# A macaron block on one core: the inner recurrent layer's input in halves of a tile, and a new deal of the feed-forward matmuls

## The edit

The inner layer's input is made for halves of a tile: `in2` becomes two stages of 32 steps, `LAG` becomes 44, and `zb[1]` holds one half per bank. The second half's read-out and transpose still go over all 128 tokens, the projections over 64. The last scan's slot goes from 1115 to 1083. The second feed-forward of tile 13 goes through the "a" columns of the window that carries tile 12 in its "b" columns; tiles 14 and 15 follow, and the last window of 27 jobs falls away. The deal counts units (a down matmul is two), allows at most `MOST` = 5 in a slot, may draw products ahead of a down matmul, and places VectorE's multiplies and gathers by a table of durations. The reciprocals for the gates are made in 4 pieces per tile instead of 8. The positions of the small operations within a window are set anew. The core of the diff:

```diff
-LAG = STEPS + 12
+PARTS = 2
+PART = STEPS // PARTS
+LAG = PART + 12
...
+LAST_SPAN = (11, 66)
...
-ROOM = 5.2
-TAKEN = {8: 2, 10: 2.5, 11: 2, 15: 1.6, 21: 2, 23: 2.5, 24: 2, 27: 1.6, 36: 2, 39: 1.2, 43: 2, 46: 1.2}
-DVE_BUSY = (13, 15, 25, 27, 39, 51)
+MOST, ROOM = 5, 4.9
+VECTOR_FREE, VECTOR_FRONT, VECTOR_ROOM = 169, 245, 412
+PASSES = dict(turned=1.2, project_v=2, project_u=2, project_b=0.6, read_out=1.6, logits=0.5)
+VECTOR_NS = dict(stats_x=210, moments_x=110, normed=250, y=220, stats_y=210, moments_y=110, x=220, stats=210,
+                 moments=110, low=210, top_logit=90, total=90, inv_total=90, top_probs=90, top_index=180,
+                 inv_pair=80, inverse=230)
+MULTIPLY_NS, GATHER_NS = 200, 275
...
+INNER_PASSES = dict(turned=1.8, project_v=1.8, project_u=1.8, project_b=0.6, read_out=1.8)
+REACH = 7
+EARLY = 3
...
-PIECES = 8
...
+PIECES = 4
...
+AT_IN2 = (
+    dict(read_out=95, y=95, stats_y=96, moments_y=97, rstd_y=98, normed=105, turned=107, affine=109,
+            project_v=111, project_b=112, project_u=112, gate_tanh=114, gate0=115, inverse0=116, inverse1=135),
+    dict(read_out=159, y=159, biased=161, stats_y=161, moments_y=162, rstd_y=163, normed=169, turned=172,
+            affine=173, project_v=175, project_b=177, project_u=177, gate_tanh=178, gate0=179, inverse0=180,
+            inverse1=186))
+AT_JOIN = dict(read_out=119, x=121)
...
+        def inner(win, k):
+            for part in range(PARTS):
+                for d in (0, -1):
+                    if win.active(d, TILES):
+                        yield part, k - d * HALVES, d
+        def behind(win, k):
+            for d in (-1, -2):
+                if win.active(d, TILES):
+                    yield k - (d + 1) * HALVES, d
+        COUNT = dict(a=TILES + 1, b=TILES - 1)
+        def tile_in(h, i):
+            if h == "a":
+                return ("a", i) if i < TILES else ("b", TILES - 3)
+            return "b", i if i < TILES - 3 else i + 1
+        def column(kind, tile):
+            if kind == "a" or tile < TILES - 3:
+                return kind, tile
+            return ("a", TILES) if tile == TILES - 3 else ("b", tile - 1)
+        def pair_of(h, i):
+            return i - 1 if h == "a" else i + 3
+        def z_of(l, d, t):
+            bank, at = (zb[0][d % 2], t) if l == 0 else (zb[1][t // PART], t % PART)
+            return bank[:, SEQS * at:SEQS * (at + 1)]
...
+            return SECOND_SPAN if n == 0 else SPAN if n + 1 < TILES else LAST_SPAN
+        tables = (IN1, AT_IN1), (JOIN, AT_JOIN), (FFN_IN, AT_FFN["a"]), (FFN_IN, AT_FFN["b"]), *zip(IN2, AT_IN2)
+        taken = [0.0] * STEPS
+        vector = [[0, 0] for _ in range(STEPS)]
+        for stage_steps, at in tables:
+            for step, passes in (INNER_PASSES if stage_steps in IN2 else PASSES).items():
+                if step in at:
+                    taken[at[step] // 2 % STEPS] += passes
+            for step in stage_steps["dve"] + (["low"] if "low" in at else []):
+                vector[at[step] // 2 % STEPS][at[step] % 2] += VECTOR_NS[step.rstrip("01234567")]
+        filled, made = {}, {}
+        def silu_slot(slots):
+            return max(slots) + (0 if slots.count(max(slots)) <= EARLY else 1)
         def deal(n):
             first, end = span_of(n)
-            room = [ROOM - TAKEN.get(slot % STEPS, 0) for slot in range(first, end + STEPS)]
+            room = [ROOM - taken[slot % STEPS] for slot in range(first, end + STEPS)]
             if n == 0:
                 room[:START - first] = [much + SECOND_ROOM for much in room[:START - first]]
             share = 10 * JOBS / sum(room[:end - first])
-            slots, slot, left = [], 0, room[0] * share
-            while len(slots) < 10 * (JOBS + BEHIND):
-                while left < 0.5:
-                    slot += 1
-                    left += room[slot] * share
-                slots.append(n * STEPS + first + slot)
-                left -= 1
-            return slots
+            todo = [(j, u) for j in range(JOBS + BEHIND) for u in range(10) if u not in (1, 3)]
+            dealt, slot, left, begun = {}, n * STEPS + first, room[0] * share, False
+            def size(unit):
+                return 2 if unit[1] < 4 else 1
+            def real(unit):
+                return unit[0] >= BEHIND if unit[1] < 4 else unit[0] < JOBS
+            def free(unit):
+                if n < 1 or not real(unit) or unit[1] in range(5, 10):
+                    return True
+                chunk = n * JOBS + unit[0] - (2 if unit[1] == 4 else BEHIND)
+                return chunk not in made or slot >= made[chunk] + (2 if begun else 3)
+            def fits(unit):
+                return slot < START or not real(unit) or filled.get(slot, taken[slot % STEPS]) + size(unit) <= MOST
+            while todo:
+                product = next((unit for unit in todo if unit[1] > 3), todo[0])
+                if free(todo[0]) and left >= size(todo[0]) - 0.5 and (fits(todo[0]) or left > 4):
+                    unit = todo.pop(0)
+                elif left >= 0.5 and todo[0][1] < 4 and product[1] > 3 and fits(product) and free(product):
+                    unit = product
+                    todo.remove(unit)
+                else:
+                    slot, begun = slot + 1, False
+                    left += room[slot - n * STEPS - first] * share
+                    continue
+                if real(unit):
+                    filled[slot] = filled.get(slot, taken[slot % STEPS]) + size(unit)
+                    begun = True
+                    if unit[1] == 9:
+                        made[n * JOBS + unit[0]] = silu_slot([dealt.get((unit[0], u), slot) for u in range(4, 10)])
+                dealt[unit] = slot
+                left -= size(unit)
+            return dealt
...
+            busy = {}
+            def over(slot, half=0, more=0):
+                work = busy.get(slot, vector[slot % STEPS])
+                front, rest = work[0] + (0 if half else more), work[1] + (more if half else 0)
+                return max(0, max(VECTOR_FREE, front) + rest - VECTOR_ROOM, front - VECTOR_FRONT)
+            def put(places, ns):
+                slot, half = min(places, key=lambda place: over(*place, ns) - over(place[0]))
+                busy.setdefault(slot, list(vector[slot % STEPS]))[half] += ns
+                return 2 * slot + half
...
+                        multiplies[h].setdefault(put([(at + m, 1 - m)], MULTIPLY_NS), []).append((n, j))
+                        downs[h].setdefault(2 * slots[j + BEHIND, 2 * m], []).append((n, j))
...
+                        at = put([(s, half) for s in range(slot, max(end, slot + 1)) for half in (0, 1)], GATHER_NS)
+                        gathers[h].setdefault(at, []).append((n, j))
...
-            return 0 <= n <= TILES or n == TILES + 1 and e < FFNS // 2 + 1
+            return 0 <= n <= TILES
...
-            return [(h, d) for h, d in (("a", w + 1), ("b", w - 3)) if win.active(d, TILES)]
+            return [(h, d) for h, d in (("a", w + 1), ("b", w - 3)) if win.active(d, COUNT[h])]
...
+                if l == 0:
+                    bank, tokens, seen = zb[0][win.parity(d)], slice(0, TOK), TOK
+                else:
+                    bank, tokens, seen = zb[1][part], rows_of(part), rows_of(part).stop
+                n = tokens.stop - tokens.start
...
-                    pe.transpose(bank[:, 3 * TOK:4 * TOK], xn[l][:], ident[:]).then_inc(stg.sem["pe"], 1)
+                    pe.transpose(bank[:, 3 * TOK:3 * TOK + seen], xn[l][0:seen, :], ident[0:seen, 0:seen])\
+                      .then_inc(stg.sem["pe"], 1)
...
-                    pe.matmul(bank[:, 0:TOK], wi[:, l, P:2 * P], xaT[l][:], start=True, stop=False,
+                    pe.matmul(bank[:, 0:n], wi[:, l, P:2 * P], xaT[l][:, tokens], start=True, stop=False,
...
+                    steps = (part + 1) * PART
+                    if l == 0 and part == PARTS - 1:
+                        pe.wait_ge(ffn_in["b"].sem["act"], ffn_in["b"].past(win, "act", "logits_copied", d - 1))
+                    pe.wait_ge(h_ready[l], win.count(STEPS, d, steps, l))
                     first = place(win.tile(d) * STEPS + l * LAG, l)
                     for n, (slot, w) in enumerate(((HI, 0), (HI, 1), (LO, 0))):
-                        mm = pe.matmul(zb[1][q][:, 2 * TOK:3 * TOK], hist[:, first + slot:first + STEPS * STATE:SLOTS],
+                        mm = pe.matmul(zb[1][part][0:SEQS * steps, 2 * TOK:3 * TOK],
+                                       hist[:, first + slot:first + steps * STATE:SLOTS],
...
-                    for j, w, on, branch, passes in products_at(win, k):
-                        gate_or_up(win, on, w, j, branch, passes)
+                    for j, w, on, branch, passes, begun in products_at(win, k):
+                        if begun:
+                            gate_or_up(win, on, w, j, branch, passes)
...
                             down(win, on, w, j, h)
```

(112 more changed lines are left out.)

145 lines of the change are left out of this document (73 added, 72 removed).

## The computation

```python
def _layer(x, g, b, W_in, b_in, W_h, b_h, W_out, b_out):
    x_n = layernorm(x) * g + b
    uv = x_n @ W_in.T + b_in                     # u and v: 128 wide each
    def step(h, uv_t):                           # scan over 1024 steps
        u_t, v_t = uv_t
        gate = sigmoid(u_t)
        cand = tanh(v_t + h @ W_h.T + b_h)
        h_new = gate * cand + (1.0 - gate) * h
        return h_new, h_new @ W_out.T + b_out
    return x + scan(step, 0, uv)

def attn(x): return _layer(_layer(x, ...layer 0), ...layer 1)

def ffn(x):                                      # E = 8 experts, hidden 352
    shared = (silu(x @ sg.T) * (x @ su.T)) @ sd.T
    probs = softmax(x @ gate_w.T)                # two best experts per token
    routed = sum over all e of comb[:, e] * (silu(x @ gw[e].T) * (x @ uw[e].T)) @ dw[e].T
    return shared + routed

x = x + 0.5 * ffn(layernorm(x))                  # x: 2 sequences, 1024 steps, 128 wide, fp32
x = x + attn(layernorm(x))
x = x + 0.5 * ffn(layernorm(x))
```

## Baseline

| what | before |
|---|---|
| median of 3 runs | 958.25 us (957.58 to 958.72) |
| profiled execution | 957.81 us, span 956.0 us |
| TensorE (PE) busy | 905.3 us, 95% |
| VectorE (DVE) busy | 797.5 us, 83% |
| ScalarE (ACT) busy | 499.0 us, 52% |
| GpSimd (POOL) busy | 245.3 us, 26% |
| chain that ended last | PE 79%, DVE 9%, issue 5%, ACT 4% |

### Profiler output for the unedited kernel

The page is one execution under the profiler, slowest core; times in us unless marked ns, Lnnn a source line. Parts: engine busy times, 40 slices in busy tenths (PEclk is TensorE's granted clock), DMA queues, the critical chain, the costliest instruction groups (busy, mean ns, idle before and its releaser), DMA issues.

```text
span 956.0 us, 35313 instructions
## 1 busy us (share of the span) xinstructions
PE 905.3 (95%) x11742; PEld 752.2 (79%) x11742; DVE 797.5 (83%) x5026; ACT 499.0 (52%) x2898; POOL 245.3 (26%) x630
## 2 busy tenths in 40 slices
PE   5779999999999999999999999999999999999987
PEld 5567778888888888888888888888888878887776
DVE  5577778889899989899999999898989898876654
ACT  5323446465555556565656565555555554544333
POOL 4232121413132322323141413132322311111110
PEclk9899999999999999999999999999999999999999
DMA  7000000000000000000000000000000000000000
GB/s 224 29 2 4 3 5 2 5 2 3 9 2 8 3 8 3 8 3 8 3 8 3 8 3 3 7 3 8 3 8 3 5 3 5 3 5 1 4 2 7
DMA packets 12582, 10.16 MB, mean 11 GB/s; under 512 B 2064, under 2 KB 11632, under 8 KB 12400
## 3 DMA queue, kind: packets, MB, share of 16 engines
q1 hardware_dynamic: 12400, 7.89, 2.9%
HBM read 6.84 MB, written 1.05 MB: 8 GB/s over the span
## 4 chain that ended last, share of the span: by engine, by line
PE 79%; DVE 9%; issue 5%; ACT 4%; DMA 1%; SPq 1%; POOL 0%; DVEq 0%
PE gu L1056 33%; PE zb L1102 23%; PE dn L1080 21%; DVE hist L929 5%; ACT feed L713 3%; DVE hidden L881 1%; DVE feed L960 1%; PE zb L983 1%; PE zb L986 1%; PE zb L1004 1%; DMA w<-expert_up 1%; DMA out<-acc_b 1%; ACT silu L719 0%; DVE acc_a L899 0%; DVE acc_b L899 0%
## 5 line engine op out<-in xcount | busy, mean ns | idle before, releaser
L713 ACT ACTIVATE feed<-zb 128x4 f32<-128x4 f32 x2048 | 286.7, 178 | 410.4 <-PE zb L1102 405.4
L1056 PE MATMUL gu<-xs,w_hi 128*128 128x256 f16 (+3 forms) x2160 | 423.3, 269 | 13.0 <-DVE hidden L881 7.1
L929 DVE TENSOR_TENSOR_SCAN hist<-coef,feed 128x24 f16<-128x24 f32 x2048 | 322.6, 195 | 79.0 <-ACT feed L713 47.1
L1102 PEld LDWEIGHTS zb<-hist,wh_hi 128*128 128x128 f16 x4096 | 257.8, 96 | 144.3 <-DVE hist L929 101.6
L1102 PE MATMUL zb<-hist,wh_hi 128*128 128x2 f16 x4096 | 341.3, 170 | 22.8 <-DVE hist L929 14.3
L1080 PE MATMUL dn<-wd,hidden 128*128 128x128 f32 (+1 forms) x1974 | 358.4, 283 | 0.3
L1056 PE MATMUL gu<-xs,w_lo 128*128 128x256 f16 (+3 forms) x1080 | 287.4, 269 | 0.0
L1080 PEld LDWEIGHTS dn<-wd,hidden 128*128 128x128 f32 (+1 forms) x1974 | 280.0, 191 | 5.6 <-DVE hidden L881 0.7
L1102 PE MATMUL zb<-hist,wh_lo 128*128 128x2 f16 x2048 | 272.2, 164 | 0.0
L881 DVE SCALAR_TENSOR_TENSOR hidden<-gu,silu 128x128 f32<-128x128 f32 (+1 forms) x864 | 236.6, 274 | 18.9 <-ACT silu L719 17.4
L960 DVE TENSOR_TENSOR feed<-hist 128x16 f32<-128x16 f16 (+1 forms) x1099 | 200.4, 182 | 39.9 <-DVE hist L929 0.9
(11 more groups left out here) (128 smaller groups left out, 563.2 us busy)
## 6 DMA issues: line engine op xcount, KB each, us to landing
w<-expert_gate SPq DMA_DIRECT2D x3, 352.0 KB, 6.5
w<-expert_up SPq DMA_DIRECT2D x3, 352.0 KB, 6.9
x<-x SPq DMA_DIRECT2D x32, 32.0 KB, 2.1
wd<-expert_down SPq DMA_DIRECT2D x4, 256.0 KB, 6.8
out<-acc_b SPq DMA_DIRECT2D x32, 32.0 KB, 1.8
wd<-expert_down SPq DMA_DIRECT2D x2, 192.0 KB, 7.5
w<-expert_gate SPq DMA_DIRECT2D x2, 176.0 KB, 7.0
w<-expert_up SPq DMA_DIRECT2D x2, 176.0 KB, 6.4
```

Of the source, the lines that this page charges most:

```text
L713: act.activation(c_slots, z.unsqueeze(2).to_broadcast([P, SEQS, 2]), ACT.Tanh, scale=1.0 / Z_SCALE).then_inc(c_ready[l], 1)
L929: dve.tensor_tensor_scan(out=hist[:, place(g, l):place(g, l) + STATE], data0=at_step(coef[l][d % 2], t), data1=feed[g % 2][:, l].rearrange ...
L1056: mm = pe.matmul(dst, part[g][:, r], src[:, low, c], start=(g == 0 and p == 0), stop=(p == last), skip_group_check=True)
L1102: mm = pe.matmul(z, wh16[w][:, l, :], hist[:, place(g - 1, l) + slot:place(g - 1, l) + STATE:SLOTS], start=False, stop=(n == 2), skip_grou ...
```

## A guess before measuring

The prediction took TensorE to bound the kernel in the middle, with a thinner end. Its terms summed as 958 - 24 - 5 + 10 + 3 - 6 = 936 us, 8 times in 10 between 918 and 950.

## Timing with the edit

Change in run time: -2.2%.

The changed kernel takes 936.64 us, median of 4 runs (935.67 to 939.17), against 958.49 us; the ratio is 0.978, 95% interval 0.976 to 0.980. The profiled execution has a span of 933.9 us, 22.1 us less than the 956.0 us of before.

A forecast was written before the change was run, and what follows sets the result against it.

The forecast's parts named there:

- 32 slots fewer, 24 us: End stretch with only inner recurrence and one feed-forward run: last scan 32 slots earlier, about 0.75 us each, saving 24 us.
- Behind the last scan 5 us less: After the last scan: 35 us before, then tile 15's input chain (about 4 us) and a 26 us window, 5 us less.
- TensorE bounds the kernel in the middle.: Middle of the run: TensorE is the limit, busy 98.24 of 100 us, with the chain of waits staying on it.
- A second input per tile 10 us: Each tile's second read-out, transpose and three projections add 0.6 us a tile on TensorE, 10 us in all.
- 32 inner steps in full slots 3 us: The 32 inner-layer steps that move into full slots cost about 3 us more.
- the deal 6 us back: Capping a slot's matmuls and spreading VectorE's work gains 6 us from waits between recurrence steps; called the least certain term.
- each of 32 input chains late by 1.2 us: Inner layer's input chain, 12 slots twice a tile: lateness stalls the recurrence 38 us, giving 974 us; slower overall: 0.09.

## Looking back

### Why the prediction was right in its time and only partly in its reasons

**The main cause: the shorter lag lets one feed-forward window of the end be dropped.** A slot is one step of the recurrence, and a window of 64 slots carries 27 feed-forward jobs; in the changed kernel the second feed-forward of tiles 12 and 13 shares one window (the pair). With the pair taken apart and the rest of the change kept, the kernel took 949.2 us; with both it takes 936.6, before it took 958.5. So 12.6 of the 22 us are the pair's and 9 those of all the rest together. Without the pair the last scan starts 20.7 us earlier than before, but leaves 46.6 us of feed-forward behind it. The pair cuts this to 28.1 us, and pays 5.8 us for it ahead of the last scan. By the program's order the pair needs the short lag, since only then is tile 13 out of the inner layer in time to go beside tile 12; no run has the pair with the long lag. The gain needs the new deal as well: with the old manner of the deal the changed kernel took 977.3 us. No run has the new deal with the long lag, so what it would give the kernel before is open.

**32 slots fewer, 24 us.** Right: the scans of the kernel before put the slots from 1055 to the end at 0.75 us each, and that stretch became 23.8 us shorter.

**Behind the last scan 5 us less.** Right in kind, a little small: 7.2 us. The prediction put about 4 us of tile 15's input chain alone there, and 26 us for a narrow window. In the trace matmuls of tile 14 still stand on the chain until 910.5 us, the transpose comes 5.4 us behind the start of the last scan, and 22.6 us follow it.

**"TensorE bounds the kernel in the middle."** This step failed for most slots. It was read from a busy TensorE (98.24 of 100 us) and from a chain of waits that stayed on it. A busy share of pipelined matmuls does not say that the engine is full: with the old manner of the deal TensorE did the same 687 matmuls of a window in 54.04 us instead of 51.31, and was still busy for 96.74% of the time. Slots with no feed-forward at all last 0.75 us, the median slot of the middle 0.76 us, and a step with 6 matmuls beside the recurrence's is 0.03 us longer than one with 4. The Trainium skill, page "Perfetto Trace Analysis", section "Identifying the Most-Contended Engine", says that matmul busy time does not tell well how near TensorE is to its limit, and names the weight loads' busy share as one of two measures to read in its place. The trace agrees in that the two differ: 82.5% for the loads beside 98.2%. What bounds most slots is the recurrence's chain through TensorE, ScalarE and VectorE, about 0.74 us a step. In a few slots TensorE does set the length: doubling some of the input's matmuls costs 0.51 us a window, 0.34 of it in one slot in which the chain stays on TensorE.

**A second input per tile 10 us, 32 inner steps in full slots 3 us, the deal 6 us back.** The sum of the three, +7 us, stood against +3.5 us up to slot 943, of which 2.5 us were there by slot 207; the window in the middle went from 51.17 to 51.31 us. The 6 us for the deal were the worst-sized term. With the old manner of the deal the kernel took 977.3 us, 41 us more, so that the halves would have made it slower than before; this is an upper measure, since the positions of the small operations were set for the new deal. Putting only the gathers by the old rule cost 12.7 us. The deal's gain comes from keeping slots short, by where VectorE's gathers stand beside the scan and by an order that the runs did not take apart further; the cap of 5 units, which the prediction named first, showed no gain. The halves' cost was measured only by its like: transposes and read-outs done twice cost 8.5 us, where 10 us were estimated.

**Missing in the sum: 5.4 us between slots 943 and 1055.** With the pair taken apart these slots took 87.7 us, as before (87.3), and with it 92.7: the loss is the pair's. Its window can start only when tile 13 is ready, and the one of tile 14 a little later again. So slots 957 to 969 and 1031 to 1033 have no feed-forward matmul at all and their neighbours one or two, where the kernel before had three to six in most. Most of these slots still take 0.75 us, and the same 27 jobs per window are pressed into 55 slots instead of 64: of the 5.4 us, 3.6 fall into slots 971 to 1025. The clock fell to 0.50 there, but with matmuls filled in that held it at 1.00 the time stayed, 936.1 us; the slots that the full clock shortened gained 2.0 us, and the filling took as much elsewhere. The half clock was a sign of the idle stretch, not the main part of its cost.

That the total came to the predicted 936 us was in part luck: the 5.4 us that the sum left out were made up by 3.5 us less in the three terms before them and 2.2 us more behind the last scan.

**The other side: each of 32 input chains late by 1.2 us.** The prediction's strongest way to a slower kernel, with the recurrence waiting for each new half of the inner layer's input. It did not happen: the slots in which the inner layer needs a new half, 59 and 27 of a window, last 0.78 and 0.82 us. With the old deal ScalarE's gate values and VectorE's reciprocals do stand on the chain of waits, with 2% and 1% of the span.

### What to carry to other kernels

Where a recurrence runs step by step beside other work, take the length of a step with nothing beside it first, here 0.75 us, and count steps. In these runs work that fitted under it cost almost nothing (a step with two more matmuls lasted 0.03 us longer in the median), and work in a slot whose chain already stayed on TensorE lengthened it (by 0.34 us). A shorter lag pays only if the work that ran beside the lost steps is removed or moves elsewhere: see what is left behind the last step. And when a total comes out as forecast, compare the terms by stretches of the same program positions before the reasons are believed.

### What the runs showed of the hardware

Slots with the recurrence alone take 0.75 us with TensorE at 0.50 of its clock, and the same slots with three unused matmuls of 256 columns in each take 0.74 to 0.77 us at 1.00. From the start of the first of the recurrence's six matmuls of 2 columns to that of the last, these slots show 0.18 us at 0.50 and 0.17 us at 1.00. How the clock fell in the changed kernel, by short stretches:

```profile
795.00:800.00 5.00, 4.86 (x66) 4.01 (x62) 4.22 (x29) 3.31 (x18) 0.63 (x2) 1.00 0.02 3
800.00:802.00 2.00, 1.45 (x23) 1.31 (x23) 1.55 (x11) 1.09 (x7) 0.00 (x0) 0.84 0.00 0
802.00:804.00 2.00, 1.90 (x21) 1.67 (x19) 1.17 (x7) 0.65 (x6) 0.00 (x0) 0.50 0.01 4
804.00:806.00 2.00, 0.69 (x12) 0.52 (x12) 1.58 (x11) 0.67 (x6) 0.08 (x1) 0.50 0.01 4
```

TensorE was busy 4.86 of 5 us at its upper level, 2.4 GHz; then the dealt matmuls thinned out, it was busy 1.45 of 2 us, and the granted clock fell in that stretch to its lower level, 1.2 GHz. The Trainium skill, page "TensorE: Matmul & The Clock Gate", section "What's actually happening", says that how busy the engine has been sets its clock, at one of these two levels. The traces agree: with filling matmuls in the same slots the clock stayed at 1.00 in the stretch from 801 to 822 us, at 0.52 and 0.51 without them.
